# Second layer of a graph network: which block the first gathers overwrite, and how many tiles a lookup round takes

**Profile.** How to read it: one execution, slowest core, us unless ns; L and a number is a source line. 1 busy time by engine, 2 the same in 40 slices (tenths; PEclk the granted TensorE clock), 3 DMA queues, 4 the chain that set the end, 5 groups by cost and what they waited for, 6 DMA issues and landing times. The chain is left out here.

```text
span 3805.1 us, 53960 instructions
## 1 busy us (share of the span) xinstructions
PE 2177.9 (57%) x13884; PEld 1776.7 (47%) x13884; DVE 2604.9 (68%) x6924; ACT 945.4 (25%) x2445; POOL 2224.7 (58%) x2151
## 2 busy tenths in 40 slices
PE   5720566650004611844357655555656699999987
PEld 4510566540004510534356554555655456666655
DVE  2973888999467954487756555644545678888885
ACT  2100000000000000100446442000001367777764
POOL 0877577778316745027477772777772456565661
PEclk7555555775557855565678777777677899999997
DMA  3000233210102311027244442533331688788871
GB/s 129 8 7 22 93 101 98 64 43 3 51 20 56 65 30 43 7 76 202 57 106 107 106 106 72 162 105 105 105 105 45 203 258 242 243 243 243 242 218 35
DMA packets 298159, 401.70 MB, mean 106 GB/s; under 512 B 121253, under 2 KB 218125, under 8 KB 296461
## 3 DMA queue, kind: packets, MB, share of 16 engines
q1 hardware_dynamic: 208152, 219.12, 18.9%
q0 software_dynamic: 87456, 170.60, 16.8%
q10 hardware_dynamic: 2373, 10.00, 0.7%
HBM read 369.49 MB, written 35.15 MB: 106 GB/s over the span
## 5 line engine op out<-in xcount | busy, mean ns | idle before, releaser
L1606 DVE TENSOR_TENSOR acc<-acc,ps 128x256 f32 x832 | 350.6, 421 | 428.9 <-PE ps L1650 422.2
L1868 POOL DMA_INDIRECT G<-XLD,src_t_sb x400 | 406.0, 1015 | 268.3 <-PE ps L2178 174.6
L765 POOL DMA_INDIRECT RECD<-REC,rank_c x416 | 457.8, 1100 | 149.7 <-issue 126.6
L1513 POOL DMA_INDIRECT a_G<-H2D,src_t_sb x416 | 402.9, 969 | 188.5 <-issue 126.4
L1650 PE MATMUL ps<-a_OH,a_G 128*128 128x128 f32 x1664 | 300.3, 364 | 208.9 <-DMA a_G<-H2D,src_t_sb 202.2
L1650 PEld LDWEIGHTS ps<-a_OH,a_G 128*128 128x128 f32 x1664 | 290.9, 276 | 218.3 <-issue 210.3
L1513 POOL DMA_INDIRECT ring<-WHD,dsts_t x320 | 303.2, 948 | 140.4 <-issue 94.7
L1650 PE MATMUL ps<-HT,ring 128*128 128x128 f32 x1408 | 251.1, 356 | 150.1 <-ACT ring L1550 147.2
L1650 PEld LDWEIGHTS ps<-HT,ring 128*128 128x128 f32 x1408 | 238.8, 265 | 162.5 <-issue 153.7
L2174 PE MATMUL ps<-HT,G 128*128 128x128 f32 x1664 | 285.8, 296 | 0.2 <-DVE acc L2087 0.2
L863 PE MATMUL ps<-win_d,X 128*128 128x25 f32 x832 | 187.6, 389 | 138.8 <-DVE X L815 138.8
(11 more groups left out here) (439 smaller groups left out, 5067.7 us busy)
## 6 DMA issues: line engine op xcount, KB each, us to landing
f_XR<-XRD SPq DMA_DIRECT2D x416, 192.0 KB
f_rowb<-LRD SPq DMA_DIRECT2D x104, 256.0 KB, 4.4
sc_lka_picked<-in_src_row_dram SPq DMA_DIRECT2D x26, 512.0 KB
X<-in_src_row_dram SPq DMA_DIRECT2D x26, 512.0 KB
HT<-DLOW SPq DMA_DIRECT2D x52, 256.0 KB
sc_lka_row<-SLOW SPq DMA_DIRECT2D x34, 256.0 KB, 3.3
lk_row<-SLOW SPq DMA_DIRECT2D x30, 256.0 KB
RECD<-REC,rank_c POOLq DMA_INDIRECT x416, 2.2
```

What stands on the lines that cost most here:

```text
L765: e.indirect_dma_start(out=g.RECD[:, :], out_offset=IOA(ap=g.rank_c[:, j:j + 1], axis=0), in_=REC[:, j, :], in_offset=None).then_inc(lande ...
L1513: e.indirect_dma_start(out=G[:, s, i, :], out_offset=None, in_=table, in_offset=IOA(ap=index[:, t:t + 1], axis=0))\
L1606: e.tensor_tensor(w, w, g.ps[i % BANKS][:, 0:D].rearrange("p (h n) -> p h n", h=2), ALU.add).then_inc(added, 1)
L1868: e.indirect_dma_start(out=G[:, t % RING, :], out_offset=None, in_=g.XLD[:, :], in_offset=IOA(ap=g.src_t[:, t:t + 1], axis=0))\
```

**Old kernel.**

| what | value |
|---|---|
| time, median of 3 runs (lowest, highest) | 3810.84 us (3804.85, 3812.26) |
| the profiled execution: its time, its span | 3806.86 us, 3805.1 us |
| mean granted clock of TensorE | 0.716 of full speed |
| busy share of the span: TensorE, VectorE, ScalarE, GpSimd | 57%, 68%, 25%, 58% |
| `stage_edges1` in the trace | about 1685 to 1858 us |
| `stage_aggregate` of the second layer in the trace | about 1858 to 2305 us |

**Task.**

```python
Wh = (x @ W_w + W_b).reshape(N, H, D)            # H = 2, D = 128
s = jnp.einsum('nhd,d->nh', Wh, a_src)
t = jnp.einsum('nhd,d->nh', Wh, a_dst)
e = jax.nn.leaky_relu(s[src] + t[dst], negative_slope=0.2)
m = jax.ops.segment_max(e, src, num_segments=N)
ex = jnp.exp(e - m[src])
denom = jax.ops.segment_sum(ex, src, num_segments=N)
alpha = ex / denom[src]
agg = jax.ops.segment_sum(alpha[:, :, None] * Wh[dst], src, num_segments=N)
```

**Change tried.** Block 0 is gathered into the ring in place of block 1, and block 1 into the reserve in place of block 0, so that the reserve holds blocks 1 and 6. The first refill of the ring (block 2) now waits for block 0's sets. `Lookup` takes the number of tiles of a round as an argument; the second layer's uses 16, in 13 turns of two rounds. Its buffers then fill the room they are cut from, so the arrays of the softmax are views of `acc`. The other layers' lookups stay at eight.

```diff
-PRE_AT = (0, WI // 2)
+PRE_AT = (0, 1, WI // 2)
...
-    def __init__(self, g, sb, name, w, turns=RI, first=0, same=None):
-        self.turns, self.first = turns, first
+    def __init__(self, g, sb, name, w, turns=RI, first=0, same=None, ru=RU):
+        self.turns, self.first, self.ru = turns, first, ru
...
-        self.row = sb(name + "_row", [P, 2, RU * P], bf16)
+        self.row = sb(name + "_row", [P, 2, self.ru * P], bf16)
...
-                for i in range(RU):
+                for i in range(self.ru):
...
-        look = Lookup(g, sb, "lk1", 2)
+        look = Lookup(g, sb, "lk1", 2, ET // (4 * RU), ru=2 * RU)
...
-        S, M, V, TG = (sb(x, [P, ET, 2]) for x in ("S", "M", "V", "TG"))
+        S, M, V, TG = (acc[:, :, :].rearrange("p h n -> p (h n)")[:, 2 * n * ET:2 * (n + 1) * ET]
+                       .rearrange("p (j w) -> p j w", w=2) for n in range(4))
...
-                second.gather(e, [g.dsts_t[:, SETS * U:2 * SETS * U]], g.WHD[:, :], ring)
-                ahead.gather(e, [g.dsts_t[:, k * SETS * U:(k + 1) * SETS * U] for k in PRE_AT], g.WHD[:, :], pre)
+                second.gather(e, [g.dsts_t[:, 0:SETS * U]], g.WHD[:, :], ring)
+                ahead.gather(e, [g.dsts_t[:, k * SETS * U:(k + 1) * SETS * U] for k in PRE_AT[1:]], g.WHD[:, :], pre)
...
-    pre_at = () if pre is None else PRE_AT[:1] + (PRE_AT[0] + 1,) + PRE_AT[1:]
+    pre_at = () if pre is None else PRE_AT
...
-            if slot is None or slot == 1:
+            if not slot:
                 return G[:, s, :, :]
-            at = slot // 2 * CREDIT + s * U
+            at = (slot - 1) * CREDIT + s * U
             return pre[:, at:at + U, :]
...
-                at, last_use = 0, None if ring is None else pre_at[1]
+                at, last_use = 0, None if ring is None else pre_at[0]
```

More of the change, by code:

```diff
@@ L418 @@
 class Lookup:
-    def __init__(self, g, sb, name, w, turns=RI, first=0, same=None):
-        self.turns, self.first = turns, first
+    def __init__(self, g, sb, name, w, turns=RI, first=0, same=None, ru=RU):
+        self.turns, self.first, self.ru = turns, first, ru
         self.w, self.per = w, 8 if w <= 2 else 2
-        self.banks = RU // self.per
+        self.banks = self.ru // self.per
         self.parts = sb(name + "_parts", [P, 3, w, NT], bf16)
-        self.row = sb(name + "_row", [P, 2, RU * P], bf16)
+        self.row = sb(name + "_row", [P, 2, self.ru * P], bf16)
         if same is None:
             self.rest = sb(name + "_rest", [P, w, NT])
-            self.hot = sb(name + "_hot", [P, 2, RU * P], bf16)
-            self.high = sb(name + "_high", [P, 2, RU, NT])
-            self.picked = sb(name + "_picked", [P, RU, w, NT])
+            self.hot = sb(name + "_hot", [P, 2, self.ru * P], bf16)
+            self.high = sb(name + "_high", [P, 2, self.ru, NT])
+            self.picked = sb(name + "_picked", [P, self.ru, w, NT])
         else:
@@ L442, in load_rows @@
         for s in range(2):
-            at = self.first * P + s * RU * P
-            e.dma_start(self.row[:, s, :], bc_row(digits[at:at + RU * P])).then_inc(self.row_in[s], 16)
+            at = self.first * P + s * self.ru * P
+            e.dma_start(self.row[:, s, :], bc_row(digits[at:at + self.ru * P])).then_inc(self.row_in[s], 16)
         with e.Fori(0, self.turns - 1) as k:
@@ L448, in load_rows @@
                 e.dma_start(self.row[:, s, :],
-                            bc_row(digits[bass.ds(k * (2 * RU * P) + (self.first + (2 + s) * RU) * P, RU * P)]))\
+                            bc_row(digits[bass.ds(k * (2 * self.ru * P) + (self.first + (2 + s) * self.ru) * P, self.ru * P)]))\
                     .then_inc(self.row_in[s], 16)
@@ L471, in make_high @@
         def make_high(k, s):
-            at = bass.ds(k * (2 * RU) + (self.first + s * RU), RU)
-            e.tensor_tensor(self.high[:, s, :, :], bc_mid(g.iota_row[:, 0:NT], RU), bc_last(high[:, at], NT),
+            at = bass.ds(k * (2 * self.ru) + (self.first + s * self.ru), self.ru)
+            e.tensor_tensor(self.high[:, s, :, :], bc_mid(g.iota_row[:, 0:NT], self.ru), bc_last(high[:, at], NT),
                             ALU.is_equal).then_inc(self.high_ready[s], 1)
@@ L490, in finish @@
             e.sem_inc(self.read[s], 1)
-            e.tensor_reduce(out[:, bass.ds(k * (2 * RU) + (self.first + s * RU), RU), :], self.picked[:, :, :, :], AX.X, ALU.add)\
+            e.tensor_reduce(out[:, bass.ds(k * (2 * self.ru) + (self.first + s * self.ru), self.ru), :], self.picked[:, :, :, :], AX.X, ALU.add)\
                 .then_inc(self.masked[s], 1)
@@ L1385, in _, with stage_edges1 @@
                     ahead.gather(e, *ahead_of)
-def stage_edges1(nc, env, SN, TN, AL, pre, ring):
+def stage_edges1(nc, env, SN, TN, AL, pre, ring, acc):
     g = env
@@ L1440, in _ @@
                 look.vector(e, g, g.dhi_s, TG)
-                e.wait_ge(look.masked[1], 2 * RI + 1)
+                e.wait_ge(look.masked[1], 2 * look.turns + 1)
                 e.wait_ge(expanded, 16)
@@ L2332, in build @@
                      [SN[:, :, :], TN[:, :, :]], g.WHD[:, :], D)], lone=g.deg_s)
-            pre = by_src.enter_context(nc.sbuf_tensor("pre1", [P, len(PRE_AT) * SETS * U, D], f32))
+            pre = by_src.enter_context(nc.sbuf_tensor("pre1", [P, (len(PRE_AT) - 1) * SETS * U, D], f32))
             acc = by_src.enter_context(nc.sbuf_tensor("acc1", [P, 2, ACCW], f32))
@@ L2337, in build @@
                 ring = own.enter_context(nc.sbuf_tensor("ring1", [P, SETS * U, D], f32))
-                run(stage_edges1, SN, TN, g.ALD, pre, ring)
+                run(stage_edges1, SN, TN, g.ALD, pre, ring, acc)
                 run(stage_aggregate, "a1", g.WHD[:, :], D, g.dsts_t, g.lrel_s, g.base_s, acc, g.ALD, 2, pre,
```

**Effect.** About level: a run takes 0.19% less time than it did.

| | median (lowest to highest) | runs | ratio to before, 95% interval |
|---|---|---|---|
| before | 3809.6 us (3799.85 to 3815.3) | 22 | |
| changed | 3801.62 us (3790.34 to 3810.5) | 22 | 0.9981 [0.9973, 0.9989] |

By the ratio the change gains 7.2 us (3809.6 x 0.0019; 4.2 to 10.3 by the interval); the medians differ by 8.0. The profiled execution of the changed kernel spans 3795.2 us against 3805.1.

What follows compares the result with a forecast made beforehand. GpSimd's 320 gathers were taken to bound the kernel where the second layer adds up its rows. 18 us from the block order plus 4 us from the lookups made 22 us, forecasting 3789 us, range 3780 to 3799.

Steps and rivals of the forecast that it cites:

- The first term: Second layer's aggregation: reading the ring's block first starts the refilling gathers about 18 us earlier, all of it reaching the end.
- The second: Lookup stage before the aggregation: 16 tiles a round remove most row-load waits, of which only about 4 us count.
- the first refill (the first gather of the aggregation that overwrites the ring) would come 18 us sooner: Second layer's aggregation: first gather that overwrites the ring starts near 1872 in place of 1889.60, about 18 us earlier.
- the stream would stay unbroken and the gain reach the end: Second layer's aggregation: still 320 gathers, reserve blocks cover the next rows' arrival, so the whole 18 us reach the end.
- VectorE's waits for row loads in the lookups would mostly go: Lookup stage: with 16 tiles a round, most of the 33.8 us wait for row loads in 52 small rounds goes.
- about 4 us of it would count, until the stage ends with its gathers: Lookup stage: gathers issued until 1846.36 land some 2 us later, VectorE's store is issued at 1850.61; about 4 us count.
- the prediction's rival: Lookup stage: doubled row loads slow each of 96 row gathers by 0.3 us, 29 us in all, 3822 us; held unlikely.

**Why the prediction was half right.**

The prediction added 18 us for the new block order and 4 us for the lookups of 16 tiles a round, 22 us in all; 7.2 us were measured. The first term was right. The second had the wrong sign: the lookups of 16 alone made the kernel 6.5 us slower, because VectorE's longer instructions hold up GpSimd's gathers and the gathers, not VectorE, end the lookup stage.

**That the first refill (the first gather of the aggregation that overwrites the ring) would come 18 us sooner after that stage began: right.** The gathers bind the aggregation, one every 1.25 us almost without a gap, and overwriting the block that is read first starts them one block earlier. From the stage's first instruction, a memset, to the first refill, 31.57 us became 13.33. With the block order changed and the lookups left at eight tiles, the kernel took 3788.52 us, a ratio of 0.9942 [0.9929, 0.9956], or 22 us less than before.

**That the stream would stay unbroken and the gain reach the end: right.** First to last refill took 399.5 us before and 399.6 after. After the first refill the gathers waited for TensorE 2.4 us in all before (45.7 - 43.25), and 4.3 after (29.4 - 25.09).

**That VectorE's waits for row loads in the lookups would mostly go: right, and without worth.** Those waits fell from 33.8 to 5.3 us, and VectorE's store was issued 38 us sooner, at 1812.36 in place of 1850.61.

**That about 4 us of it would count, until the stage ends with its gathers: the step that failed, with the wrong sign.** The prediction took the gathers of the lookup stage as fixed, and VectorE's store as what ended that stage in the kernel before. Both were wrong. The next stage's first memset came 12.62 us after the start of the last gather in before, 12.71 in the changed kernel, and 12.7 to 13.0 in the five other kernels that were run, while after VectorE's store was issued it came anything from 6.3 to 60.1 us later. So the gathers set the end of that stage already in before, and no saving on VectorE could count. I had read the later of two times, the store's issue at 1850.61 against the end of the last gather at 1846.36, as the one that ends the stage, without asking what each takes until it is done.

And the gathers did not stay as they were. The main cause of the small gain is that the compare of the 16-tile lookups, 0.78 us in place of 0.52, holds up GpSimd's gathers: one that starts under it took 1.31 us in place of 0.95, and the stage's 121 transfers were busy 132.0 us against 124.1. Of these 7.9 us some 4.4 were lost under the compare (6.0 us against 1.6), 2.2 beside the softmax and 0.8 beside the masks of the high digits. This moved the start of the aggregation, with a stage start 1.1 us later, by 8.1 us, so that of 18.2 us only 10.1 were left at the first refill. With the lookups of 16 and the old block order the kernel took 6.5 us more than before, 3815.11 us, ratio 1.0017 [1.0006, 1.0028]. With the compare moved to ScalarE and the rest as in the changed kernel, the transfers fell to 122.5 us and the time to 3794.31 us, ratio 0.9955 [0.9941, 0.9969]. That run also shifted when the gathers met VectorE's other instructions, so 6.0 us of its 9.5 are the compare's own.

The Trainium skill has this in its page "SBUF — State Buffer", section "SBUF: two separate sides": VectorE and GpSimd share one pair of ports, which goes wholly to whichever of the two began first, against VectorE's instructions in the modes that use two ports, and against its instructions with two SBUF inputs where GpSimd's reads SBUF (the gathers' row numbers lie in SBUF). The trace agrees in what it can show. Gathers were held under the bf16 compare, under the `tensor_tensor` that makes the masks of the high digits (two SBUF inputs), under the softmax's scans, where they took up to 1.69 us, and under its additions and products of 832 elements, where they took up to 1.80 us. With the order alone changed, a gather that ran under a reciprocal of 5.36 us with one SBUF input took 0.94 us. That the first to begin goes first fits in part. In the changed kernel the five compares that began 0.55 to 0.61 us after a transfer took 0.88 to 0.96 us in place of 0.74, but transfers that began 0.31 and 0.50 us before a compare were held all the same, for 1.19 and 1.36 us. How the ports are handed over is not visible in any run here.

**That the doubled row loads could crowd the gathers and cost 29 us (the prediction's rival): the wrong mechanism for a loss that was real.** GpSimd lost 7.9 us in all, not 0.3 us on each of 96 gathers. With the row loads cut to a sixteenth, in a single execution, and a DMA share of 0.31 in place of 0.75, the transfers were still busy 133.5 us.

What stays open. The timed runs do not add up as neatly as the traces: by the first refill the new order alone is 17.3 us ahead of before (1872.29), the lookups alone 6.3 behind (1895.92) and both together 10.1 ahead, which adds up within 1 us, while the timed differences are -22, +6.5 and -7.2 us. The three intervals are each 6 to 10 us wide. The last layer, which the change does not touch, also varies from one execution to the next: from the first to the last of its row loads there are 682.2 us in before, 684.3 in the changed kernel, 681.9 with the order alone and 689.4 with the compare on ScalarE. The loss was not split between the compare's length and how its 3.00 us round keeps step with the gathers. The stage's first transfer started 1.1 us later in the changed kernel; why is not known.

**What to carry to other kernels.**

Where GpSimd issues the gathers that end a stage, count what VectorE runs beside them as a cost to them: making VectorE finish sooner by longer instructions can lengthen the stage, and moving one instruction to an idle engine can be worth more than removing waits. When two engines finish a stage close together, measure how long each one's last instruction takes until the next stage begins before calling one of them the end. And where one buffer is refilled and another is not, read the refilled one first: the refills start a whole block sooner, and no cost of it showed here.

**What the runs showed of the hardware.**

- Gathers fell into step with VectorE in the lookups of 16: a round of 3.00 us and two gathers with their issue of 2.97 us met in the same phase again for stretches of the stage. That this made the loss larger was not tested by itself.
- A bf16 compare of 128x2048 took 0.78 us over contiguous elements and 5.40 us when it walked both tensors in steps of 1024 elements, and a gather under the latter took up to 5.36 us.
- The hold-up went both ways: a compare of 0.74 us took 0.90 us when it began 0.57 us after a gather, and the gather kept its 0.95 us.
- A gather under ScalarE's instructions of 2.00 us on the same tiles kept its 0.95 us.
- From the start of the last gather of a stage to the first instruction of the next stage there were 12.6 to 13.0 us in seven kernels. What these are made of was not taken apart.
